# GpSimd's bias additions over four tiles of tokens, as one operation or as four

## The chip, the core and the metric

The kernel runs on one core of a Trainium2 chip. The core has TensorE (PE, matrix products), VectorE (DVE), ScalarE (ACT), GpSimd (POOL) and SyncE (SP, which issues the DMAs). They share the on-chip memory SBUF; products land in PSUM. The metric is device time in microseconds (us), smaller being better; the median of three runs before the change is 3766.49 us.

## What is computed

Sixteen sequences of 512 tokens with 256 features in fp32 go through six residual blocks. `LN` is a normalization without weights.

```python
x = x + 0.5 * L0_ffn(LN(x))     # stages A: three cycles of a small network that mixes feature halves
x = x + L0_attn(LN(x))          # stage  B: causal attention, 16 heads, rotary parts
x = x + 0.5 * L0_ffn(LN(x))     # stage  C: as A
x = x + 0.5 * L1_ffn(LN(x))     # stage  D
x = x + L1_attn(LN(x))          # stages E, E2: attention with strided keys, then a layer norm, an MLP, a layer norm
x = x + 0.5 * L1_ffn(LN(x))     # stage  F

def L1_ffn(x):                  # 256 -> 64 -> 64 x 16 -> 64 -> 256
    h = relu((x @ Win + bin_)[..., None] * W1 + b1)
    return ((h * W2).sum(-1) + b2) @ Wout + bout
def L1_attn(x):
    h = layer_norm(x + attention(x), gamma, beta)            # attention ends with @ Wout + bout
    return layer_norm(h + relu(h @ W1 + b1) @ W2 + b2, gamma, beta)
```

The row vectors `bout` (twice), `beta`, `gamma` and `beta + b2` are what the changed operations add or multiply.

## The kernel before

A sequence is held whole in SBUF: `X` is `[128, 3, 4, 256]`, 128 partitions, three sequences in flight (index `c`), four tiles of 128 tokens, 256 features; `XN` beside it has the normalized values and, in stages E and E2, a running sum. `rows` holds the five row vectors of 256, copied to all partitions.

The order of all work is written out by hand in the string `TURN`, a list of steps such as `-1:xt.F`: step `xt` of stage F for the sequence one behind. A turn of the loop takes about 221 us (L1233 of stage F starts at 1680.29 us and again at 1901.31 us) and carries three sequences at different stages; `all_steps` repeats it, with a fill before and a drain behind. Each engine walks the same list of steps and does its own part of each; semaphores (`Signal`, and `full`/`free` counters of the eight PSUM banks) tie them together. Nothing reorders an engine's own sequence.

The steps that matter here:

- `normal` (L808 to L816): VectorE makes `XN` from `X` with four `tensor_scalar` (L815), one for each tile of tokens.
- `xt`: TensorE transposes `XN`, ScalarE copies it to `XT`, and GpSimd's `transposed` adds row vectors. In stages D and F it adds `bout_d` to `X` (L1233); in E it adds `bout_e` to `XN` (L1238) and `beta_r` to `X` (L1239); in E2 it multiplies `XN` by `gamma_r` (L1243), waits for that, and adds `betab2_r` (L1244). In E and E2 it first waits until TensorE has transposed `XN`. VectorE waits on `biased` before it adds a result to the same tile, several steps later.
- `inner` (stages D and F): TensorE makes a product from `XT` and `m_in`, ScalarE makes eight Relus of it (L1172), and VectorE folds them into `G` with one `tensor_scalar` (L921) and seven `scalar_tensor_tensor` (L927). `mout` is TensorE's product from `G`.
- `turn` (stage B): VectorE multiplies with cosines and sines (L865, L866) and shuffles (L868); GpSimd adds the halves (L1254) and rounds to another type (L1259). `content` has GpSimd casts (L1268), copies by ScalarE (L1104, L1108, L1114). `exp` in stage B is followed by GpSimd's causal mask (L1275).
- `tf` (A, C): VectorE's four `tensor_tensor` for each half of the tokens (L824 to L828). `max`: VectorE reduces rows of scores from PSUM (L889). `stats` ends on GpSimd with a power (L1217).
- TensorE's matmuls all carry L465 and its transposes L476, a helper's lines.

Around stage F the list of steps reads (with `1:` a sequence in stage B, `0:` one that enters stage E):

```
1:exp.B.2.0 -1:normal.F 1:turn.B.3.k 1:sum.B.1.3 0:stats.E 1:exp.B.2.1 1:sum.B.2.0 -1:xt.F 1:turn.B.3.q
0:normal.E 1:exp.B.2.2 -1:inner.F 1:content.B.3 1:sum.B.2.1 1:exp.B.2.3 1:sum.B.2.2 1:max.B.3.0 -1:mout.F
```

Of the kernel before, what the change touches and what calls it, by code (L numbers as in the profile page):

```python
# [10 lines left out]
ALU = mybir.AluOpType  # L11
# [3 lines left out]
P = 128  # L15
# [88 lines left out]
def build(nc, ins, out):  # L104
    x_in = ins["L0_attn_x"]
    N, T, C = x_in.shape
    TT, KT = T // P, C // P
    assert T == 512 and C == 256
    x_v = x_in.rearrange("q (t p) d -> q p t d", p=P)
    o_v = out.rearrange("q (t p) d -> q p t d", p=P)  # L110
    _, e_tiles, _ = attention_shapes("E", T)
    E_SLOTS = sum(e_tiles)
    E_SLOT = [sum(min(n, t) for n in e_tiles) for t in range(TT)]
# [5 lines left out]
    with ctx:  # L119
        def sb(name, shape, dt=F32):  # L120
            return ctx.enter_context(nc.sbuf_tensor(name, shape, dt))
# [31 lines left out]
        bout_e, gamma_r, beta_r, betab2_r, bout_d = (rows[:, n, :] for n in range(5))  # L153
# [25 lines left out]
        X = sb("X", [P, CH, TT, C])  # L179
        XN = sb("XN", [P, CH, TT, C])  # L180
# [48 lines left out]
        def steps_of(*names):  # L229
            return [st for st in STEPS if st[0] in names]  # L230
# [24 lines left out]
        biased = Signal("biased", [(e, st[2]) for st in steps_of("xt") for e in biased_in.get(st[:2], [])])  # L255
# [47 lines left out]
        with nc.Block() as block:  # L303
# [38 lines left out]
            for w in range(2):  # L342
                for j in range(4):
                    v = ins["L1_attn_bqkv"][w * C:(w + 1) * C].rearrange("(g h e) -> h e g", h=4, e=HD)[j]
# [74 lines left out]
        def when_full(eng, *key):  # L419
            b, n = J[key]  # L420
            eng.wait_ge(full[b], n)
            return ps[:, b, :]
# [12 lines left out]
        with nc.Block() as block:  # L435

            @block.tensor
            def _(pe):
# [173 lines left out]
                def maxima(s, q, g, m):  # L612
                    keys, _, _ = attention_shapes(s, T)
                    if m == 0:
                        pe.wait_ge(hi_ready.sem, hi_ready.at(s, q, g, contents_in[s][-1]))
                    parts = parts_of((s, q, g), hi=True)
                    rounds = max_rounds(s, g, T)[m]
                    banks = [pair_bank(), pair_bank()]
                    dst = [take(banks[pair], "max", s, q, g, m, pair, width=2) for pair in (0, 1)]
                    for t, first, nk in rounds:  # L620
                        for a, b in parts:
                            for j in range(4):
                                at, step = first[j // 2], keys[4 * g] // keys[4 * g + j]
                                row = slice(ROWS * j, ROWS * j + ROWS)
                                last = mm(dst[j // 2][:, j % 2, at:at + nk[j // 2]], HI[row, a, t * P:(t + 1) * P],
                                          HI[row, b, 0:nk[j // 2] * step:step], (a, b) == parts[0],
                                          s == "E" and (a, b) == parts[-1])
                                if s == "E" and j % 2 and (t, (a, b)) == (rounds[-1][0], parts[-1]):
                                    last.then_inc(full[banks[j // 2]], 1)
                    if s == "B":  # L630
                        for pair in (0, 1):
                            for t, first, nk in rounds:
                                at = first[pair] + t * P
                                for b in range(4):
                                    for n in range(2):
                                        row = slice(ROWS * (2 * pair + n), ROWS * (2 * pair + n + 1))
                                        last = mm(dst[pair][ROWS * b:ROWS * b + ROWS, n, at:at + P], ident_b[row, row],
                                                  mask_q[row, b, :], False, True)
                            last.then_inc(full[banks[pair]], 1)
# [26 lines left out]
                def add_up(s, q, g, kt):  # L666
                    _, tiles, _ = attention_shapes(s, T)
                    if s == "B":
                        pe.wait_ge(masked.sem, masked.at(q, g, kt))
                    for pair in (0, 1):  # L670
                        if s == "E" and kt < tiles[4 * g + 2 * pair]:
                            read_out(pe, "exp", s, q, g, kt, pair)
                    read_out(pe, "v", s, q, 0)
                    b = sum_bank
                    dst = take(b, "sum", s, q, g) if kt == 0 else ps[:, b, :]
                    q0 = kt * P if s == "B" else 0
                    for j in range(4):
                        h = 4 * g + j
                        if kt < tiles[h]:
                            v = VB[:, kt, h, :] if s == "B" else VE[:, E_SLOT[kt] + h, :]  # L680
                            last = mm(dst[32 * j:32 * j + HD + 1, q0:T], v, PR[:, tile_of((s, q, g, kt)), j, q0:T],
                                      kt == 0, kt == tiles[h] - 1)
                    if kt == depth(s, g, T) - 1:
                        last.then_inc(full[b], 1)
                    else:
                        last.then_inc(sum_done.sem, 1)
# [526 lines left out]
            def _(pool):  # L1213
# [2 lines left out]
                    pool.wait_ge(var_ready.sem, var_ready.at(s, q))  # L1216
                    pool.tensor_tensor(rstd[:, c, :], var[:, c, :], neg_half[:], ALU.pow).then_inc(rstd_ready.sem, 1)  # L1217

                def bcast(v):
                    return v.unsqueeze(1).broadcast_to([P, TT, C])  # L1220

                linked = [0]

                def link(ins_):
                    ins_.then_inc(pool_step, 1)
                    linked[0] += 1
                    pool.wait_ge(pool_step, linked[0])

                def transposed(s, q):
                    c = q % CH  # L1230
                    if s in "DF":
                        pool.wait_ge(xn_ready.sem, xn_ready.at(s, q))
                        pool.tensor_tensor(X[:, c], X[:, c], bcast(bout_d), ALU.add).then_inc(biased.sem, 1)  # L1233
                    elif s == "E":
                        pool.wait_ge(xn_ready.sem, xn_ready.at(s, q))
                        for f in range(KT):
                            when_full(pool, "xt", s, q, f)
                        pool.tensor_tensor(XN[:, c], XN[:, c], bcast(bout_e), ALU.add).then_inc(biased.sem, 1)  # L1238
                        pool.tensor_tensor(X[:, c], X[:, c], bcast(beta_r), ALU.add).then_inc(biased.sem, 1)  # L1239
                    elif s == "E2":  # L1240
                        for f in range(KT):
                            when_full(pool, "xt", s, q, f)
                        link(pool.tensor_tensor(XN[:, c], XN[:, c], bcast(gamma_r), ALU.mult))  # L1243
                        pool.tensor_tensor(XN[:, c], XN[:, c], bcast(betab2_r), ALU.add).then_inc(biased.sem, 1)  # L1244

                def rotated(q, g, w):
                    a, b = rope_parts(q)
# [58 lines left out]
                for name, *a in STEPS:  # L1306
                    if name == "h1" and a == ["A", 0, 0]:
                        constants()
                    if name == "stats":
                        power(*a)  # L1310
                    elif name == "latent":
                        power("KV", a[1])
                    elif name == "centre":
                        power("E3", *a)
                    elif name == "xt":
                        transposed(*a)
                    elif name == "turn":
                        rotated(*a[1:])
                    elif name == "content":
                        contents(*a)  # L1320
                    elif name == "exp" and a[0] == "B":
                        causal(*a[1:])
# [61 lines left out]
```

## Time and profile before

| | value |
|---|---|
| median of 3 runs | 3766.49 us (3765.93 to 3772.34) |
| profiled execution | 3778.47 us, its span 3776.5 us |
| TensorE busy | 3513.1 us, 93% |
| VectorE busy | 2296.3 us, 61% |
| ScalarE busy | 1934.1 us, 51% |
| GpSimd busy | 957.0 us, 25%, 1037 instructions |
| chain that ended last | PE 75%, DVE 19%, ACT 3%, issue 2%, POOL 1% |

The profile comes from one execution. Each instruction is named by its line in the kernel, its engine and its output and input tiles. A timeline lists instructions by start, in us from the start of the span, and merges neighbours of one kind; in brackets stands the idle time before, and the work that ended it. An instruction is reported from its issue to its end, so a time during which it is held up by another engine counts as its own. The list of waits adds up the idle time by the one who waits and the one waited for.

### The profile page before, as it was taken

The page shows a single profiled execution, that of the slowest core. Times are in us where ns is not written, and L with a number is a line of the kernel's source. Part 1 is how long each engine was busy: PE and PEld are TensorE (multiplying, and loading weights), DVE is VectorE, ACT ScalarE, POOL GpSimd, SP SyncE. Part 2 cuts the span into 40 slices and gives each one's busy share as a digit, 9 for nine tenths or more (in the row PEclk, how much of TensorE's full clock was granted, in tenths as well). Part 3 has the DMA queues.
Part 4 walks back from the last instruction along what each step waited for, and adds up shares of the span by engine and source line. Part 5 has one row for each costly group of instructions (what it writes and reads, how often), then busy time and mean ns, then how long its engine had stood idle before and what let it go on. Part 6 is the DMA issues. An engine that isn't in the chain of part 4 may idle for free.

```text
span 3776.5 us, 63466 instructions
## 1 busy us (share of the span) xinstructions
PE 3513.1 (93%) x24928; PEld 1994.7 (53%) x24928; DVE 2296.3 (61%) x4778; ACT 1934.1 (51%) x3075; POOL 957.0 (25%) x1037
## 2 busy tenths in 40 slices
PE   5778999999999999999999999999999999999966
PEld 3344555555555555555555555555555565555443
DVE  3446565666756666675666667566666756566442
ACT  2244645546464554646455464645546465554522
POOL 2213132231313223131322313123231313323111
PEclk8798999999999999999999999999999999999977
DMA  3000000000000000000000000000000000000000
GB/s 90 1 1 1 1 1 12 1 12 1 10 3 1 12 1 12 1 7 7 1 12 1 12 1 1 12 1 12 1 12 1 1 12 1 12 1 7 1 6 6
DMA packets 40884, 27.74 MB, mean 7 GB/s; under 512 B 19601, under 2 KB 39697, under 8 KB 40593
## 3 DMA queue, kind: packets, MB, share of 16 engines
q1 hardware_dynamic: 40592, 23.69, 2.2%
q8 instruction: 203, 3.33, 0.4%
q14 instruction: 89, 0.72, 0.1%
HBM read 15.30 MB, written 8.39 MB: 6 GB/s over the span
## 4 chain that ended last, share of the span: by engine, by line
PE 75%; DVE 19%; ACT 3%; issue 2%; POOL 1%; DVEq 0%; ACTq 0%; POOLq 0%
PE ps L465 67%; PE ps L476 7%; DVE G L927 3%; DVE XN L815 2%; DVE stats L806 2%; DVE MX L889 1%; DVE XN L868 1%; DVE MX L883 1%; DVE XN L865 1%; DVE X L969 1%; DVE XN L866 1%; DVE LT L855 1%; DVE mv L796 1%; DVE XN L960 1%; ACT L1146 1%
## 5 line engine op out<-in xcount | busy, mean ns | idle before, releaser
L1146 ACT ACTIVATE PR<-ps 128x1024 f32<-128x1024 f32 (+4 forms) x720 | 540.3, 795 | 604.9 <-PE ps L465 603.4
L465 PE MATMUL ps<-MAT 32*128 32x512 f32 (+5 forms) x4928 | 602.2, 520 | 68.0 <-ACT MAT L1108 52.1
L889 DVE TENSOR_REDUCE MX<-ps 128x2 f32<-128x1024 f32 (+3 forms) x512 | 392.2, 819 | 216.4 <-PE ps L465 214.2
L1217 POOL TENSOR_TENSOR rstd<-var,neg_half 128x4 f32<-128x4 f32 x144 | 150.1, 1042 | 1465.1 <-DVE var L798 1288.9
L465 PEld LDWEIGHTS ps<-MAT 32*128 32x128 f32 (+2 forms) x4928 | 275.7, 203 | 367.0 <-issue 237.5
L883 DVE TENSOR_REDUCE MX<-ps 128x2 f32<-128x1024 f32 (+6 forms) x256 | 219.7, 900 | 299.5 <-PE ps L465 299.5
L465 PE MATMUL ps<-XT,cn_w 128*128 128x256 f32 x1536 | 363.8, 390 | 11.5 <-DVE XT L826 10.8
L465 PE MATMUL ps<-other,cn_w 128*128 128x512 f32 (+2 forms) x1152 | 319.1, 481 | 14.9 <-ACT other L1066 7.6
L465 PEld LDWEIGHTS ps<-XT,cn_w 128*128 128x128 f32 x1536 | 289.7, 194 | 80.3 <-issue 22.4
L1275 POOL TENSOR_SCALAR_AFFINE_SELECT PR<-PR 128x512 f32<-128x512 f32 x256 | 178.9, 699 | 455.5 <-ACT PR L1146 455.1
L1254 POOL TENSOR_TENSOR MAT<-XN 128x512 f32<-128x512 f32 x128 | 163.7, 1279 | 478.4 <-DVE XN L868 478.4
L465 PE MATMUL ps<-HI 32*128 32x256 f32 (+4 forms) x3072 | 218.7, 374 | 45.1 <-DVE MX L889 23.8
L465 PE MATMUL ps<-XT,w_up 128*128 128x512 f32 x512 | 243.3, 610 | 1.0 <-ACT XT L1046 0.9
L815 DVE TENSOR_SCALAR XN<-X,mv,rstd 128x256 f32<-128x256 f32 x384 | 220.3, 635 | 25.3 <-POOL rstd L1217 23.9
L465 PE MATMUL ps<-w_down,other 128*128 128x256 f32 x1024 | 227.4, 380 | 0.0
L824 DVE TENSOR_TENSOR other<-other,XT 128x256 f32<-128x256 f32 x192 | 118.4, 617 | 171.8 <-ACT other L1089 171.8
L465 PEld LDWEIGHTS ps<-HI 32*128 32x128 f32 x3072 | 120.7, 197 | 179.7 <-issue 131.2
L465 PEld LDWEIGHTS ps<-w_down,other 128*128 128x128 f32 x1024 | 193.4, 190 | 33.8 <-issue 7.7
L1268 POOL CAST HI<-MAT 128x512 fp32r<-128x512 f32 (+3 forms) x256 | 156.3, 623 | 198.3 <-ACT MAT L1114 152.0
L1172 ACT ACTIVATE other<-ps,cols 128x512 f32<-128x512 f32 x256 | 174.9, 788 | 58.2 <-PE ps L465 58.2
L465 PE MATMUL ps<-XT,w_qk 128*128 128x512 f32 (+3 forms) x512 | 198.4, 535 | 0.8 <-ACT XT L1049 0.8
L465 PE MATMUL ps<-PR,VB 128*17 128x512 f32 (+3 forms) x2048 | 193.6, 457 | 1.5 <-POOL PR L1275 1.4
(158 smaller groups left out, 5530.7 us busy)
## 6 DMA issues: line engine op xcount, KB each, us to landing
X<-in_L_attn_x SPq DMA_DIRECT2D x16, 512.0 KB, 4.1
out<-X SPq DMA_DIRECT2D x16, 512.0 KB, 2.9
w_up<-in_L_attn_W SPq DMA_DIRECT2D x1, 1024.0 KB, 7.1
w_down<-in_L_attn_W SPq DMA_DIRECT2D x1, 1024.0 KB, 9.0
w_krope<-in_L_attn_W_krope SPq DMA_DIRECT2D x1, 512.0 KB, 4.1
w_qk<-in_L_attn_Wqkv SPq DMA_DIRECT2D x4, 128.0 KB, 4.3
cn_w<-in_L_ffn_cn_w SPq DMA_DIRECT2D x1, 256.0 KB, 4.2
w_qrope<-in_L_attn_W_qrope SPq DMA_DIRECT2D x1, 256.0 KB, 2.9
```

What stands on the lines that cost most here:

```text
L465: return pe.matmul(dst, lhsT, rhs, start=start, stop=stop, skip_group_check=True)
L476: last = pe.transpose(dst[:, t * P:(t + 1) * P], src(t), ident[:])
L815: last = dve.tensor_scalar(XN[:, c, t, :], src[:, t, :], mv[:, c, t, 0:1], rstd[:, c, t:t + 1], ALU.subtract, ALU.mult)
L824: dve.tensor_tensor(WT[:, a, tok], TF[:, a, tok], XT[:, c, 1, tok], ALU.mult)
L883: last = dve.tensor_reduce(MX[:, t0:t0 + len(parts), at], src[:, :, 0:len(parts) * nk].rearrange("p j (t k) -> p t j k", k=nk), AX_X, ALU.max)
L889: last = dve.tensor_reduce(MX[:, t, at], src[:, :, a:a + nk[pair]], AX_X, ALU.max)
L1146: freed(act.activation(PR[0:m, tile_of((s, q, g, kt)), 2 * pair:2 * pair + 2, q0:T], ps[0:m, b:b + 2, 0:T - q0], ACT.Exp, scale=SCALE[s]), ...
L1172: last = act.activation(U[:, area_of[s], j, :], src, ACT.Relu, scale=c_mw1[:, j:j + 1], bias=c_mb1[:, j:j + 1])
L1217: pool.tensor_tensor(rstd[:, c, :], var[:, c, :], neg_half[:], ALU.pow).then_inc(rstd_ready.sem, 1)
L1254: pool.tensor_tensor(dst, a, b, ALU.add).then_inc(rope_sum.sem, 1)
L1268: pool.tensor_copy(HI[:, content_tile((s, q, g), w, hi=True), 0:n], MAT[:, content_tile((s, q, g), w), 0:n]).then_inc(hi_ready.sem, 1)
L1275: pool.affine_select(out=p, in_=p, compare_op=ALU.is_ge, fill=0.0, base=0, pattern=[[0, 4], [1, P]], channel_multiplier=-1).then_inc(maske ...
```

## The change

Each call on all four tiles of tokens, `[128, 4, 256]` with a row vector broadcast over the tiles, becomes four calls on `[128, 256]`. The waits ahead of a call are unchanged, the last of the four carries the semaphore, and the order of steps is as before.

```diff
-                def bcast(v):
-                    return v.unsqueeze(1).broadcast_to([P, TT, C])
-
+                def by_tile(dst, row, op):
+                    for t in range(TT):
+                        last = pool.tensor_tensor(dst[:, t, :], dst[:, t, :], row, op)
+                    return last
+
                 def transposed(s, q):
                     c = q % CH
                     if s in "DF":
                         pool.wait_ge(xn_ready.sem, xn_ready.at(s, q))
-                        pool.tensor_tensor(X[:, c], X[:, c], bcast(bout_d), ALU.add).then_inc(biased.sem, 1)
+                        by_tile(X[:, c], bout_d, ALU.add).then_inc(biased.sem, 1)
                     elif s == "E":
                         pool.wait_ge(xn_ready.sem, xn_ready.at(s, q))
                         for f in range(KT):
                             when_full(pool, "xt", s, q, f)
-                        pool.tensor_tensor(XN[:, c], XN[:, c], bcast(bout_e), ALU.add).then_inc(biased.sem, 1)
-                        pool.tensor_tensor(X[:, c], X[:, c], bcast(beta_r), ALU.add).then_inc(biased.sem, 1)
+                        by_tile(XN[:, c], bout_e, ALU.add).then_inc(biased.sem, 1)
+                        by_tile(X[:, c], beta_r, ALU.add).then_inc(biased.sem, 1)
                     elif s == "E2":
                         for f in range(KT):
                             when_full(pool, "xt", s, q, f)
-                        link(pool.tensor_tensor(XN[:, c], XN[:, c], bcast(gamma_r), ALU.mult))
-                        pool.tensor_tensor(XN[:, c], XN[:, c], bcast(betab2_r), ALU.add).then_inc(biased.sem, 1)
+                        link(by_tile(XN[:, c], gamma_r, ALU.mult))
+                        by_tile(XN[:, c], betab2_r, ALU.add).then_inc(biased.sem, 1)
```

## Rows read from the trace of the kernel before

**Rows 1.** Waits, whole span: waiter <- waited for: total us, times, longest us.
```profile
PE ps L465 <- ACT MAT L1108: 52.1, 14, 3.7
...
PE ps L465 <- DVE G L927: 26.6, 16, 7.1
```

**Rows 2.** Waits of TensorE from 3620 us to the end.
```profile
PE ps L465 <- DVE G L927: 14.2, 2, 7.1
```

**Rows 3.** Timeline, ACT and PE, stage F: start, us, instruction, [idle before <- releaser].
```profile
1681.31 5.47 ACT L1172 ACTIVATE other<-ps,cols 128x512 f32<-128x512 f32 x8 [0.85 <-PE ps L465]
...
1687.90 1.22 PE L465 MATMUL ps<-MAT 32*128 32x128 f32 x8 [3.72 <-ACT MAT L1108]
...
1692.24 3.78 PE L465 MATMUL ps<-m_out,G 128*128 128x256 f32 x8 [0.72 <-DVE G L927]
```

**Rows 4.** Windows: stretch, its length, busy us of engines, granted clock, DMA.
```profile
1688.00:1692.00 4.00, 3.52 (x40) 1.62 (x40) 3.86 (x5) 0.51 (x2) 2.21 (x3) 0.50 0.00 0
```

**Rows 5.** Timeline of VectorE in stage F, single instructions.
```profile
1680.37 2.42 DVE L815 TENSOR_SCALAR XN<-X,mv,rstd 128x256 f32<-128x256 f32 x1
...
1682.71 1.36 DVE L815 TENSOR_SCALAR XN<-X,mv,rstd 128x256 f32<-128x256 f32 x1
...
1683.99 0.82 DVE L815 TENSOR_SCALAR XN<-X,mv,rstd 128x256 f32<-128x256 f32 x1
...
1684.73 0.72 DVE L815 TENSOR_SCALAR XN<-X,mv,rstd 128x256 f32<-128x256 f32 x1
1685.37 0.54 DVE L921 TENSOR_SCALAR G<-other,cols 128x512 f32<-128x512 f32 x1
...
1687.52 1.04 DVE L927 SCALAR_TENSOR_TENSOR G<-other,cols,G 128x512 f32<-128x512 f32 x1
...
1691.43 0.75 DVE L927 SCALAR_TENSOR_TENSOR G<-other,cols,G 128x512 f32<-128x512 f32 x1
```

**Rows 6.** Timeline of VectorE, L815 with GpSimd idle.
```profile
1707.27 1.38 DVE L815 TENSOR_SCALAR XN<-X,mv,rstd 128x256 f32<-128x256 f32 x4 [1.14 <-POOL rstd L1217]
```

**Rows 7.** Timeline of GpSimd in stage F.
```profile
1680.29 2.35 POOL L1233 TENSOR_TENSOR X<-X,rows 128x1024 f32<-128x1024 f32 x1
1682.59 1.33 POOL L1254 TENSOR_TENSOR MAT<-XN 128x512 f32<-128x512 f32 x1
1684.05 0.61 POOL L1259 CAST HI<-MAT 128x512 fp32r<-128x512 f32 x1
1684.62 0.69 POOL L1275 TENSOR_SCALAR_AFFINE_SELECT PR<-PR 128x512 f32<-128x512 f32 x1
```

**Rows 8.** Groups by line and shape, GpSimd: count | busy us, mean ns | idle before.
```profile
L1254 POOL TENSOR_TENSOR MAT<-XN 128x512 f32<-128x512 f32 x128 | 163.7, 1279 | 478.4 <-DVE XN L868 478.4
...
L1233 POOL TENSOR_TENSOR X<-X,rows 128x1024 f32<-128x1024 f32 x32 | 75.3, 2354 | 3.0 <-DVE XN L815 3.0
L1238 POOL TENSOR_TENSOR XN<-XN,rows 128x1024 f32<-128x1024 f32 x16 | 37.8, 2361 | 128.1 <-PE ps L476 128.1
...
L1268 POOL CAST HI<-MAT 128x128 fp32r<-128x128 f32 x16 | 4.7, 292 | 3.9 <-ACT MAT L1114 3.9
```

**Rows 9.** Timeline of GpSimd and VectorE in stage E.
```profile
1698.91 2.36 POOL L1238 TENSOR_TENSOR XN<-XN,rows 128x1024 f32<-128x1024 f32 x1 [8.05 <-PE ps L476]
...
1699.49 0.42 DVE L904 TENSOR_TENSOR ATN<-ps,rden 128x256 f32<-128x256 f32 x1
```

**Rows 10.** Timeline of GpSimd, VectorE and TensorE in stage E2.
```profile
1615.09 2.35 POOL L1244 TENSOR_TENSOR XN<-XN,rows 128x1024 f32<-128x1024 f32 x1
...
1615.50 2.22 DVE L824 TENSOR_TENSOR other<-other,XT 128x256 f32<-128x256 f32 x1 [2.14 <-ACT other L1089]
...
1618.43 0.42 DVE L828 TENSOR_TENSOR XT<-XT,other 128x256 f32<-128x256 f32 x1
...
1621.54 0.95 DVE L889 TENSOR_REDUCE MX<-ps 128x2 f32<-128x768 f32 x1
...
1623.08 0.73 PE L465 MATMUL ps<-HI 32*128 32x128 f32 x16
```

## Prediction of the change's effect on the time

> **What bounds the kernel now.** I read the list of waits first, for TensorE alone, since the table of the page has TensorE busy for 93% of the span and GpSimd for 25%. GpSimd's own work can only cost time where another engine waits for it, and no row of TensorE names an addition of L1233 to L1244. Two rows of that list come once in nearly every turn of the loop: TensorE waits for ScalarE's copy at L1108 (14 times) and for VectorE's G at L927 (16 times, 26.6 us) [rows 1]. Two of the 16 lie in the drain at the end and take 14.2 us [rows 2]; 12.4 us stay for 14 turns, 0.89 us each.
>
> Next I read the timeline of one turn (a turn is 221 us) where these waits lie. TensorE has finished the product of stage F's `inner`, ScalarE makes its eight Relus from 1681.31 to 1686.78 us and the copies behind them, and TensorE starts again at 1687.90 us; it stops once more, 0.72 us, for G, and runs on at 1692.24 us [rows 3]. The granted clock there is the lower of its two levels, 1.2 GHz, after that idle time [rows 4]. The first of the two waits is ScalarE's and nothing of the change touches it. The second is VectorE's, which is busy without a gap from 1680.37 us to the last L927 at 1692.18 us [rows 5].
>
> Why VectorE takes so long is seen when its rows are laid beside GpSimd's. A tensor_scalar of L815 (128x256, both tensors in SBUF) takes 1.38 us for four where GpSimd is idle, a start each 0.34 us [rows 6]. In this place one takes 2.42 us, and its three fellows 1.36, 0.82 and 0.72 us [rows 5]. Each ends 0.14 to 0.15 us after a GpSimd instruction ends: 1682.79 after 1682.64 (L1233), 1684.07 after 1683.92 (L1254), 1684.81 after 1684.66 (L1259), 1685.45 after 1685.31 (L1275) [rows 5, 7]. So one VectorE instruction waits for a whole GpSimd instruction, goes, and the next waits for the next one: the two engines take turns, even where GpSimd's instructions stand back to back. L927 (two inputs in SBUF) suffers too, 1.04 us against 0.75 us [rows 5].
> The Trainium skill's page "SBUF — State Buffer", section "Who interferes with whom", says why: VectorE and GpSimd share a port pair, held for a whole instruction by whoever issues first, and the other blocks fully. The trace agrees (2.42 us against 0.34).
>
> **What the change does, part by part.** 80 additions and multiplications of 128x1024 (32 of L1233, 16 of each of four others) become 320 of 128x256. The trace has none of that size on this engine. The addition of 512 columns takes 1279 ns, that of 1024 takes 2354 ns [rows 8], so 2.10 ns a column and 0.20 us fixed; 256 columns come to 0.74 us. Below, the fixed part can't be less than nothing (0.54 us); above, a whole cast of 128 columns takes 0.29 us [rows 8], so the fixed part is at most that (0.83 us). I take 0.74. Back to back an instruction starts 0.05 us before the one ahead is reported ended (L1254 at 1682.59 against 1682.64) [rows 7], so four pieces take 0.74 + 3 x 0.69 = 2.81 us for 2.35. GpSimd's work grows by 80 x 0.46 = 37 us. It is busy for 25% of the span: this is off the path wherever VectorE is not at the shared port.
>
> Places, one for each call in a turn:
> *Stage D (L1233, 1641.8 us in this turn) and stage E (L1238, L1239).* VectorE runs reductions and operations with PSUM inputs beside them. Such an instruction is not slowed: L904 takes 0.42 us inside L1238 as elsewhere [rows 9]. What queues behind on GpSimd are casts for a `max` that TensorE reaches some 20 us later. Nothing, either way.
> *Stage E2 (L1243, L1244).* L824 is issued 0.41 us into L1244 and takes 2.22 us instead of 0.42 [rows 10]. With pieces, L1244 begins some 0.4 us later, at about 1615.5, and its four pieces alternate with the four VectorE operations of the first half (each piece 0.55 at the port, each operation 0.28 behind it): 4 x 0.83 + 0.14 = 3.46 us from 1615.50, end 1618.97, for 1618.85 now (L828) [rows 10]. The mask of L1275 behind comes 0.2 to 0.9 us later. TensorE uses this work only at the `max` of 1623.08 us, and the last L889 before it ends at 1622.49 [rows 10]: 0.6 us of cover against 0.1 to 0.3 us of delay. Zero; if the cover went, 0.3 us a turn.
> *Stage F (L1233 at 1680.29 us): here the change reaches the path.* Of the delays that VectorE has now, I rebuild each with the rule of turns. Pieces end at 1681.03 and then every 0.74 us (the port is held 0.13 us by VectorE in between, most of it beside the piece's fixed part, as L1254 shows with 1.33 us for 1.28): 1681.77, 1682.51, 1683.25. The four L815 end 0.15 us behind, the last at 1683.40 in place of 1685.45: 2.05 us earlier. But L1254, L1259 and L1275 are still to come, and now they meet G's operations instead of L815. L1254 runs 1683.20 to 1684.53; L921, ready at 1683.33, ends at 1684.82 where it would end at 1683.87: 0.95 us given back. L1259 and L1275 each hold back one L927 by 0.27 us: 0.54 given back. The later casts of L1268 and the mask of L1275 meet L927 as they do now. 2.05 - 0.95 - 0.54 = 0.56 us, less up to 0.1 for one more meeting that falls badly. I take 0.50 us a turn. ScalarE is no new limit: the sixth input of G is there before 1686 us, when the third L927 runs. TensorE has 0.72 us to give in this turn (0.89 in the mean), so all of 0.50 reaches it, and since TensorE is without idle time for the rest of the turn, it stays.
> *Fill and drain.* In the drain VectorE waits for ScalarE ahead of G by more than the gain; nothing.
>
> Sum: 14 turns x 0.50 = 7.0 us. The profiled execution has a span of 3776.5 us and a time of 3778.47 us; by its own measure 3771.5 us. It stands 12 us above the median of the timed runs, 3766.49 us; the gain is taken over to that unchanged: 3759.5 us, 0.19% less.
>
> **The rivals.**
> *(a) The pieces are cheaper than a line through two sizes says.* If the fixed 0.20 us of a piece lies wholly beside its predecessor, four pieces take the 2.35 us of now. VectorE is let in just the same, each of three further waits is 0.15 us shorter, and the gain is 0.50 + 0.45 = 0.95 us a turn, more than TensorE's 0.89 us of waiting: at most 12.4 us, 3754 us. For: L1254 stretched by only 0.05 us with VectorE in between. Against: casts of 128 and 512 columns lie on a line with the same fixed part.
> The Trainium skill's page "GPSIMD Engine Reference", section "Elementwise — side-by-side cycle accounting", gives 2.6 cycles an element at 1.2 GHz, so 2.17 ns, and 4497 ns for 2048 columns, which leaves some 0.06 us of fixed cost; as an estimate by that page four pieces take 2.5 us and this rival is right. The slope of the trace (2.10 ns) agrees with it, the fixed part (0.20 us) does not.
> *(b) GpSimd keeps the port across its pieces.* Then the first L815 waits for all four: 2.81 us in place of 2.35, 0.46 us later, and all behind it too, G included: 14 x 0.46 = 6.4 us, and with the upper bound of a piece (0.83) 3.17 us and 11.5 us: 3773 to 3778 us, slower. It decides from the moment that a following piece takes the port ahead of a waiting VectorE instruction. For: a piece needs no new wait, and starts 0.05 us before its predecessor's end. Against: L1254 also started early and VectorE got in before it, in 14 turns alike.
> *(c) The delays only change their place.* VectorE meets as many GpSimd instructions as it has in its queue, and what L815 gains L921 and L927 lose whole: the rebuilt sum falls from 0.50 to 0 to 0.2 us a turn, 3764 to 3767 us. The sum of GpSimd's work in the place grows by 0.46 us, which speaks for this.
> *(d) TensorE's clock.* If it starts at another moment, the low stretch of its clock falls otherwise on the work; the three runs of before spread over 6.4 us. It shifts any case by a few us either way.
>
> **How the numbers follow.** Forecast 0.50, (a) 0.13, (b) 0.13, (c) 0.24, with (d) inside each. The change can't fail to do what it says, as the instructions are counted in the code. The forecast's own range is 3755 to 3765 us. To hold 8 in 10 the range goes down past (a) and up to the foot of (b): 3750 to 3772 us. A measurement can tell about 0.2%, 7.5 us, which is 3759.0 and 3774.0 us. The forecast lies at that bound, so half of its 0.50 counts as faster, and 0.13 of (a) and 0.05 of the clock: 0.43. Slower is (b), 0.13, and a little of (c) with a bad clock: 0.15. The rest, 0.42, is the same.
>
> **What would show it.** In the profile of after: pieces of 0.74 us (0.54 to 0.83); in stage F four L815 of 0.8, 0.8, 0.8 and 0.8 us instead of the first 2.42; L921 there about 1.5 us in place of 0.54; the last L927 0.5 us earlier against the start of L1233; TensorE's wait for L927 down from 12.4 to some 5 us in 14 turns, that for L1108 unchanged; the turn 0.5 us shorter. If the first L815 still takes over 2.4 us, (b) is right. If L927's wait is unchanged, (c). A new wait of TensorE for L889 or L828 some 10 us after L1243 would show the cover of stage E2 gone.

## The result, and the profile after

The changed kernel takes 3758.63 us (median of 17 runs, 3754.66 to 3761.77), the kernel before 3773.34 us in the same comparison (17 runs, 3765.89 to 3781.89). The ratio is 0.9959, with a 95% interval of 0.9950 to 0.9968: faster by 0.41%. The forecast was 7.0 us or 0.19%, in the same direction, and the medians differ by 14.7 us. The time named, 3759.5 us, lies within 1 us of the measured one by luck: the median of before came out 7 us higher here than the 3766.49 us that it was reckoned from, and the gain 8 us larger than forecast.

The page of the changed kernel (busy us, share of the span, instructions; PEld is TensorE's weight loading, which overlaps its products):

```profile
span 3753.3 us, 63754 instructions
PE 3497.1 (93%) x24928; PEld 1986.9 (53%) x24928; DVE 2290.7 (61%) x4778; ACT 1934.0 (52%) x3075; POOL 1009.7 (27%) x1325
```

GpSimd has 288 more instructions and 53 us more work (37 us were forecast), and TensorE is busy for 16.0 us less with the same 24928 matmul instructions. The list of waits of the same kernel:

```profile
PE ps L465 <- ACT MAT L1108: 52.1, 14, 3.7
...
PE ps L465 <- DVE MX L889: 32.0, 31, 6.0
PE ps L465 <- DVE G L927: 17.3, 16, 7.1
```

The wait for ScalarE's copy is unchanged. The wait for G is 17.3 us for 26.6 [rows 1]; two of its 16 are the drain's, 14.2 us as before [rows 2], so the 14 turns went from 12.4 to 3.1 us. The wait for L889 grew from 30.0 to 32.0 us. 1.1 us of that lie in the first 400 us (27.7 for 26.6 us); not_f below, which leaves stage F's addition whole, has them too (27.6), and f_only has not (26.6). So they come with the pieces of the other stages. The remaining 0.9 us come with stage F's pieces (4.3 us behind that point in the changed kernel and in f_only, 3.4 before and in not_f). In the two profiled executions these waits and TensorE's busy time make up the span: -9.3 + 2.0 - 16.0 = -23.3 us, and the span fell by 23.2 us. The execution of before stands 5 us above its median and that of after 3 us below, so the 16.0 us also hold what one execution of a kernel differs from another.

Stage F of one turn, as [rows 5] and [rows 7] show it of before. The four L815 in this place are those of `0:normal.E`, the step behind `-1:xt.F` in the list; they normalize another sequence and stand in VectorE's queue ahead of G. The timeline of GpSimd, then of VectorE, in the changed kernel. L1228 is now the line of the pieces, L1256 that of the addition of `turn` (before L1254), L1261 the cast (L1259), L1277 the mask (L1275).

```profile
1671.71 0.73 POOL L1228 TENSOR_TENSOR X<-X,rows 128x256 f32<-128x256 f32 x1
1672.40 0.77 POOL L1228 TENSOR_TENSOR X<-X,rows 128x256 f32<-128x256 f32 x1
...
1673.86 0.78 POOL L1228 TENSOR_TENSOR X<-X,rows 128x256 f32<-128x256 f32 x1
1674.60 1.31 POOL L1256 TENSOR_TENSOR MAT<-XN 128x512 f32<-128x512 f32 x1
1676.04 0.62 POOL L1261 CAST HI<-MAT 128x512 fp32r<-128x512 f32 x1
1676.62 1.08 POOL L1277 TENSOR_SCALAR_AFFINE_SELECT PR<-PR 128x512 f32<-128x512 f32 x1
```

```profile
1671.79 0.80 DVE L815 TENSOR_SCALAR XN<-X,mv,rstd 128x256 f32<-128x256 f32 x1
1672.51 0.81 DVE L815 TENSOR_SCALAR XN<-X,mv,rstd 128x256 f32<-128x256 f32 x1
...
1673.97 0.82 DVE L815 TENSOR_SCALAR XN<-X,mv,rstd 128x256 f32<-128x256 f32 x1
1674.71 1.48 DVE L921 TENSOR_SCALAR G<-other,cols 128x512 f32<-128x512 f32 x1
1676.23 0.98 DVE L927 SCALAR_TENSOR_TENSOR G<-other,cols,G 128x512 f32<-128x512 f32 x1
1677.24 1.00 DVE L927 SCALAR_TENSOR_TENSOR G<-other,cols,G 128x512 f32<-128x512 f32 x1
...
1682.19 0.75 DVE L927 SCALAR_TENSOR_TENSOR G<-other,cols,G 128x512 f32<-128x512 f32 x1
```

Read the ends. The first piece ends at 1672.44 us and the first L815 at 1672.59; the second piece at 1673.17 and the second L815 at 1673.32; the fourth L815 ends at 1674.79 us, 3.08 us after the addition's start, where it took 5.16 us. Then L921 meets L1256 and ends 0.28 us behind it: 1.48 us for 0.54. Two L927 meet the cast and the mask. The last L927 ends 11.23 us after the addition's start, against 11.89 before; over the 14 turns it is 11.17 to 11.37 us against 11.88 to 11.98.

TensorE in the same turn:

```profile
1679.33 1.09 PE L465 MATMUL ps<-MAT 32*128 32x128 f32 x8 [3.72 <-ACT MAT L1108]
...
1683.00 3.63 PE L465 MATMUL ps<-m_out,G 128*128 128x256 f32 x8 [0.17 <-DVE G L927]
```

The 3.72 us are those of before, the wait for G is 0.17 for 0.72 us [rows 3].

### The profile page after: what moved, and what is told of

Same layout as the page of the kernel before. It is cut to its first block, busy times and chain, and to the rows that moved or that the text cites. A ratio compares the mean times of both kernels' runs of the same rounds, so it can differ in the third digit from the quotient of the medians.

```text
span 3753.3 us, 63754 instructions
## 1 busy us (share of the span) xinstructions
PE 3497.1 (93%) x24928; PEld 1986.9 (53%) x24928; DVE 2290.7 (61%) x4778; ACT 1934.0 (52%) x3075; POOL 1009.7 (27%) x1325
## 4 chain that ended last, share of the span: by engine, by line
PE 75%; DVE 19%; ACT 3%; issue 2%; POOL 1%; DVEq 0%; ACTq 0%; POOLq 0%
PE ps L465 67%; PE ps L476 7%; DVE G L927 3%; DVE stats L806 2%; DVE XN L815 2%; DVE MX L889 2%; DVE XN L868 1%; DVE MX L883 1%; DVE XN L865 1%; DVE X L969 1%; DVE XN L866 1%; DVE LT L855 1%; DVE mv L796 1%; DVE XN L960 1%; ACT L1146 1%
## 5 line engine op out<-in xcount | busy, mean ns | idle before, releaser
L889 DVE TENSOR_REDUCE MX<-ps 128x2 f32<-128x1024 f32 (+3 forms) x512 | 392.3, 819 | 211.7 <-PE ps L465 209.6
L1277 POOL TENSOR_SCALAR_AFFINE_SELECT PR<-PR 128x512 f32<-128x512 f32 x256 | 177.7, 694 | 429.6 <-ACT PR L1146 429.3
L1256 POOL TENSOR_TENSOR MAT<-XN 128x512 f32<-128x512 f32 x128 | 163.3, 1276 | 478.0 <-DVE XN L868 478.0
L815 DVE TENSOR_SCALAR XN<-X,mv,rstd 128x256 f32<-128x256 f32 x384 | 190.6, 558 | 25.3 <-POOL rstd L1217 23.9
L824 DVE TENSOR_TENSOR other<-other,XT 128x256 f32<-128x256 f32 x192 | 95.4, 497 | 172.9 <-ACT other L1089 172.2
```

What stands on the lines that cost most here:

```text
L815: last = dve.tensor_scalar(XN[:, c, t, :], src[:, t, :], mv[:, c, t, 0:1], rstd[:, c, t:t + 1], ALU.subtract, ALU.mult)
L889: last = dve.tensor_reduce(MX[:, t, at], src[:, :, a:a + nk[pair]], AX_X, ALU.max)
L1256: pool.tensor_tensor(dst, a, b, ALU.add).then_inc(rope_sum.sem, 1)
L1277: pool.affine_select(out=p, in_=p, compare_op=ALU.is_ge, fill=0.0, base=0, pattern=[[0, 4], [1, P]], channel_multiplier=-1).then_inc(maske ...
```

## The experiments

The rival explanations at the start: **P**, one VectorE instruction at a time waits for one GpSimd instruction at the shared port, and this reaches TensorE in stage F alone; **Q**, the gain comes from stage E2's shorter block of L824, or from D and E. Behind them stands the part that is no wait: TensorE's 16 us of busy time. Ratios are to the kernel before in the same comparison. All kernels compute the whole of what is asked; some do useless work besides. A diff shows the line that matters, cut out of its surroundings.

**Stage F alone, and everything else alone**

```diff
# f_only: four pieces in F, whole in D, E, E2; not_f: the other way round
-by_tile(X[:, c], bout_d, ALU.add)
+by_tile(X[:, c], bout_d, ALU.add, 1 if s == "D" else 4)     # number of pieces; not_f: 4 if s == "D" else 1
```

> Only stage F's addition is in four pieces; D, E and E2 as before. Theory P (VectorE and GpSimd take turns at the shared SBUF port, and it reaches TensorE only in stage F): the whole effect of the change, ratio 0.996 (0.995 to 0.997), TensorE's wait for G about 0.17 to 0.4 us a turn. Rival Q (the gain comes from the shorter block of L824 in stage E2, or from E and D): ratio 1.000.

> D, E and E2 in four pieces, stage F's addition whole. Theory P: ratio 1.000 within 0.001, TensorE's wait for G still 0.7 to 1.5 us a turn, although L824 in stage E2 is held for under 1.1 us instead of 2.2. Rival Q: the effect of the change, ratio 0.996.

Measured: f_only 3757.36 us, ratio 0.9949 (0.9935 to 0.9963); not_f 3773.3 us, ratio 0.9998 (0.9989 to 1.0008). The wait for G, in f_only and then in not_f:

```profile
PE ps L465 <- DVE G L927: 17.7, 16, 7.1
```

```profile
PE ps L465 <- DVE G L927: 27.3, 16, 7.1
```

In not_f no L824 takes over 0.95 us (before up to 2.22), and the time doesn't move: a block of VectorE that is shortened off the path is worth nothing. Q falls; within the intervals the whole effect is stage F's 16 calls. These two profiled executions have nearly one mean granted clock (0.949 and 0.948 of full speed), as that of before has not (0.944). Between them the wait for G differs by 9.6 us, TensorE's busy time by 4.9 us (3500.5 and 3505.4) and the span by 15.5 us. Here the wait is the larger part.

**Two pieces, and eight**

```diff
# f_halves: two calls of 128x512 in stage F; f_eighths: eight of 128x128
+by_tile(X[:, c], bout_d, ALU.add, 2)     # f_halves
+for t in range(TT):                      # f_eighths
+    for h in (0, 128):
+        last = pool.tensor_tensor(X[:, c, t, h:h + 128], X[:, c, t, h:h + 128], bout_d[:, h:h + 128], ALU.add)
```

> Only stage F's addition, in two pieces of two tiles. Theory P by the rule of turns: pieces of 1.27 us; the first L815 ends at 1.42 us after L1233's place, the second at 2.7, the third waits for L1254 (3.9), the fourth for L1259 (4.6), and L921 meets L1275; G 0.1 to 0.3 us earlier than before, less than half of the 0.54 us that four pieces bring. Ratio 0.998 to 0.999. If the gain came from the first hold alone being shorter (rival: only the longest hold counts), two pieces would bring 1.1 us of the 1.7 us and with it most of the gain: ratio 0.996 to 0.997.

Measured: 3779.94 us, ratio 1.0003 (0.9993 to 1.0014). The wait for G is 26.6 us, that of before. VectorE in f_halves, stage F of one turn:

```profile
1679.82 1.33 DVE L815 TENSOR_SCALAR XN<-X,mv,rstd 128x256 f32<-128x256 f32 x1
1681.08 1.36 DVE L815 TENSOR_SCALAR XN<-X,mv,rstd 128x256 f32<-128x256 f32 x1
1682.36 1.36 DVE L815 TENSOR_SCALAR XN<-X,mv,rstd 128x256 f32<-128x256 f32 x1
1683.64 0.81 DVE L815 TENSOR_SCALAR XN<-X,mv,rstd 128x256 f32<-128x256 f32 x1
1684.37 0.85 DVE L921 TENSOR_SCALAR G<-other,cols 128x512 f32<-128x512 f32 x1
...
1690.87 0.75 DVE L927 SCALAR_TENSOR_TENSOR G<-other,cols,G 128x512 f32<-128x512 f32 x1
```

The longest L815 fell from 2.42 to 1.36 us, and G is complete 11.88 us after the addition's start (1679.74 us), as before: the piece that one L815 is spared, L815, L921 and a later cast's L927 pay. This is rival (c) of the prediction in its pure form. The rule of turns had put the four L815 right; of the expected 0.1 to 0.3 us at G nothing was left.

> Only stage F's addition, in eight pieces of 128 columns. By the rule of turns the four L815 end 2.1 us after the first piece starts, and G some 2 us earlier than before, for the later pieces meet L927 at little cost; but GpSimd's casts of L1268 behind come about 1 us later, and TensorE gets a new wait for them of about 0.5 us a turn ahead of max, in the place of its wait for G. Ratio 0.997 to 1.000, no better than four pieces. Rival (smaller is simply better for VectorE, GpSimd has time to spare): ratio 0.992 to 0.995, like the early addition.

Measured: 3754.17 us, ratio 0.9955 (0.9939 to 0.9972). The waits of TensorE in f_eighths (L1285 is the casts' line there, L1268 of before):

```profile
PE ps L465 <- POOL HI L1285: 21.0, 23, 2.4
...
PE ps L465 <- DVE G L927: 14.2, 2, 7.1
```

The wait for G is gone from all 14 turns, and 14 new waits for GpSimd's casts stand in its place, 11 us in all (10.1 us in 9 before). The eight pieces end 4.62 us after the first one starts, the four L815 take 1.90 us together, and the last L927 ends 9.90 us after the addition's start, 2 us earlier than before:

```profile
1673.59 4.62 POOL L1246 TENSOR_TENSOR X<-X,rows 128x128 f32<-128x128 f32 x8
```

```profile
1673.67 1.90 DVE L815 TENSOR_SCALAR XN<-X,mv,rstd 128x256 f32<-128x256 f32 x4
```

The mechanism is as expected. The time is below the expected range, and the ratio can't be told from that of four pieces.

**The whole addition at another moment**

```diff
# f_early; f_early_four has all additions in four pieces besides
-                    elif name == "xt":
+                    elif name == "normal" and a[0] == "F":
+                        transposed(*a)
+                    elif name == "xt" and a[0] != "F":
                         transposed(*a)
```

> Stage F's addition whole, but issued at the step normal.F, some 6 us earlier on GpSimd, where VectorE is at PSUM operands and statistics; all else as before. Theory P: no L815 is held for 2.4 us, G is ready before TensorE gets to it, its wait for G in the 14 turns is gone (12.4 us less than before, 0.2 us a turn less than after), ratio 0.994 to 0.996, faster than the pieces. If the size of GpSimd's instruction as such were what counts and not where it meets VectorE: no gain, 1.000.

> As f_early, and all additions in four pieces. By theory P the pieces have nothing left to bring once the addition of stage F is away from L815: ratio to before the same as f_early, 0.990 to 0.991. If smaller pieces help in the other stages too, 0.989 or less; if GpSimd's longer work costs, 0.992.

Measured: f_early 3740.57 us, ratio 0.9904 (0.9891 to 0.9918); f_early_four 3739.36 us, ratio 0.9917 (0.9902 to 0.9932); the two medians stand 1.2 us apart. VectorE in f_early, stage F, and below it GpSimd's addition:

```profile
1665.49 0.48 DVE L815 TENSOR_SCALAR XN<-X,mv,rstd 128x256 f32<-128x256 f32 x1
1665.89 1.35 DVE L815 TENSOR_SCALAR XN<-X,mv,rstd 128x256 f32<-128x256 f32 x1
...
1668.54 0.53 DVE L921 TENSOR_SCALAR G<-other,cols 128x512 f32<-128x512 f32 x1
```

```profile
1659.90 2.37 POOL L1236 TENSOR_TENSOR X<-X,rows 128x1024 f32<-128x1024 f32 x1 [0.23 <-DVE XN L815]
```

The addition has 128x1024 again and takes 2.37 us, but VectorE is at operations with a PSUM operand, a shuffle and statistics, and none of them is longer than elsewhere (L865 0.68 us, the shuffle 0.74). The other three instructions of GpSimd still meet the L815, which take 3.13 us in all for 5.08. G is complete before TensorE comes; only the drain's 14.2 us of waiting are left. So the size of GpSimd's instruction costs only in the place where it meets VectorE, and once it is out of the way the pieces bring nothing that these runs can tell. The gain is 0.96%, against 0.51% for f_only in the same comparison, and beyond the expected range (0.994 to 0.996). It is also more than the wait: 12.4 us of waiting went, and the span fell by 38.7 us, since TensorE's busy time fell by 28.5 us (3484.6 for 3513.1 us) and the wait for L889 grew by 2.3 (32.3 for 30.0).

**What is in the clock's part**

In the kernel before, TensorE's granted clock falls to the lower level in each of the 14 turns around the end of its 3.72 us of idle time (from 1.6 us ahead of it to 1.0 us behind), and in each a second time some 20 us later, in the turn shown after it has been busy for over 5 us without a gap. The windows of before, one turn (columns: stretch, length, busy us of PE, PEld, DVE, ACT, POOL, clock as a share of 2.4 GHz, DMA):

```profile
1908.00:1912.00 4.00, 2.93 (x40) 1.31 (x40) 3.86 (x5) 1.53 (x4) 2.52 (x3) 0.73 0.02 6
1912.00:1916.00 4.00, 2.74 (x7) 2.20 (x8) 3.93 (x5) 0.00 (x0) 0.00 (x0) 0.50 0.00 0
...
1920.00:1924.00 4.00, 4.00 (x63) 2.72 (x59) 2.57 (x6) 1.14 (x3) 3.76 (x4) 1.00 0.43 144
1924.00:1928.00 4.00, 4.00 (x22) 3.75 (x21) 2.49 (x11) 0.00 (x0) 1.58 (x2) 0.86 0.02 5
1928.00:1932.00 4.00, 4.00 (x18) 1.59 (x18) 1.18 (x4) 0.67 (x4) 0.00 (x0) 0.50 0.00 0
```

In the changed kernel the second fall is missing in three turns of 14. One of them, from the end of the first low stretch on:

```profile
1041.00:1236.00 195.00, 192.62 (x1370) 107.48 (x1366) 125.06 (x265) 115.07 (x178) 51.90 (x67) 1.00 0.00 1
```

That turn lasts 217.98 us (from `mout` to `mout`), its neighbours 220.1 and 220.6. In the kernel before no turn of the 13 is shorter than 220.62. Five kernels look for what decides it, and a sixth moves the idle time. All six are below.

```diff
# f_early_pad: f_early, two useless products ahead of mout in stage F. before_pad: the kernel before, one product of 192 columns
+if s == "F" and n == 0:
+    for _ in range(2):
+        mm(dst[:, 0:C], ident[:], m_out[:])
+    pe.wait_ge(g_ready.sem, g_ready.at(s, q))
# before_fill, after_fill, early_fill: seven useless products in the 3.72 us, ahead of exp.B.2.3
+if (s, g, kt) == ("B", 2, 3):
+    for _ in range(7):
+        mm(ps[:, spare, 0:C], ident[:], m_out[:])
```

> As f_early, with two more products of 128x256 on TensorE ahead of mout in stage F (overwritten at once): TensorE is busy about 0.9 us where the kernel before waits 0.72 us for G. f_early's turns are 2.9 us shorter than those of before, only 0.9 us of it the wait for G; the rest lies in shorter stretches of the low clock. Theory H1 (the low stretch grows with TensorE's idle time ahead of mout): the low stretches stay short as in f_early, the turn is 0.9 us longer than f_early's, ratio 0.993 to 0.995. Theory H2 (what counts is at which moment the turn falls on the clock's changes, whoever fills the time): the low stretches are those of before, and the ratio is 0.999 to 1.001.

> The kernel before (whole addition, in its old place), with one more product of 128x192 on TensorE (overwritten at once) ahead of mout in stage F, in the 0.72 us where it waits for G. G comes no earlier. H1 (TensorE's idle time there lengthens its low clock): the wait for G falls to about 0.2 us, the low stretches shrink towards those of after, and useless work makes the kernel faster, ratio 0.995 to 0.998. H2 (idle time there has no part in it): ratio 1.000 to 1.002, low stretches as before.

Measured: f_early_pad 3751.96 us, ratio 0.9949 (0.9936 to 0.9963), its turns 0.89 us longer than f_early's and still 2.0 us shorter than those of before. The time spoke for H1, the low stretches only in part: 10 of its 14 turns have a second one, for 4 in f_early and 14 in before. before_pad didn't bear H1 out: ten runs of one program gave 3738 to 3742 us five times, at a mean granted clock of 0.959 to 0.960, and 3769 to 3772 us five times, at 0.945. Its ratio, 0.9958 (0.9929 to 0.9986), is the mean of two times. Its profile is of the second kind; of the first there is none. So one program, with the same work, differs by 30 us from run to run together with its clock, and neither H1 nor H2 says which of the two it will be.

> The kernel before, with seven products of 128x256 that nothing reads, ahead of exp.B.2.3, in the 3.72 us where TensorE waits for ScalarE's copy of L1108. If that idle time is what brings the clock down, the stretch behind it runs at the upper clock: 3 to 5 us a turn less, TensorE's work ahead of mout takes 1.8 us instead of 3.6, and its wait for G grows to about 2.5 us (G doesn't come earlier): ratio 0.985 to 0.995. If the clock falls all the same: 1.000 to 1.003.

> The changed kernel with the same filling. If the clock stays up, TensorE now waits for G throughout, and all that VectorE gains in stage F reaches it: 0.6 us a turn, 8 to 9 us, ratio to before_fill 0.9975; that is the direct part of the change without the clock's part. If the clock falls all the same: the ratio of the change itself, 0.996.

> The early addition with the same filling: G comes some 2.8 us earlier than before, TensorE hardly waits for it. If the clock stays up: no low stretch in a turn, the fastest of all, ratio to before 0.975 to 0.985. If the clock falls all the same: 0.990 to 0.993.

Measured: before_fill 3765.35 us, ratio 0.9989 (0.9977 to 1.0001); after_fill 3743.52 us, 0.9933 (0.9916 to 0.9950); early_fill 3750.29 us, 0.9952 (0.9934 to 0.9969). The wait for G in before_fill and in after_fill (L933 there):

```profile
PE ps L465 <- DVE G L933: 43.8, 16, 7.1
```

```profile
PE ps L465 <- DVE G L933: 33.8, 16, 7.1
```

With the idle time filled TensorE does its work ahead of `mout` at the upper clock and in before_fill waits 2.11 us for G in a turn (2.5 was expected); but then the clock falls in or behind that wait instead. The time, 0.9989, is neither of the two that were expected. In after_fill, which waits 1.40 us for G in each turn, 4 of the 14 turns have no low stretch at all. The pair gives the change once more: G 10.0 us less, L889 5.2 us more, TensorE's busy time 16.6 us less (3516.6 for 3533.2), -21.4 us, and the spans differ by 21.3 us. The wait for G gives 10.0 us, as 8 to 9 were expected, but half of it is lost at L889 (4.8 us are left); the expected ratio of the two, 0.9975, missed the clock's part again (3743.52 / 3765.35 = 0.9942). early_fill was to be the fastest, or at 0.990 to 0.993; it is neither, and slower than f_early by 10 us. The 52.0 us of waiting for L1108 are filled down to 7.0 us, but TensorE is busy for 44.7 us more and waits for VectorE's reductions for 11.0 us more (43.3 for 32.3): -45.0 + 44.7 + 11.0 = +10.7 us, spans +10.4. Of the filling's own cost the clock gives back little: no wait for G is left in the 14 turns, and still each turn has a low stretch, now some 20 us behind the filling.

```diff
# f_early_content: f_early with two steps of TURN exchanged
--1:inner.F 1:content.B.3
+1:content.B.3 -1:inner.F
```

> As f_early, with the step content.B.3 ahead of inner.F, so that ScalarE's two copies no longer wait behind eight Relus. Expected: TensorE's idle time of 3.72 us a turn (its wait for L1108) is gone or under 1 us; G comes 1.2 us later than in f_early and TensorE waits 1 to 2.5 us for it instead. If TensorE's idle time there is what brings its clock down, the low stretches shrink too: ratio 0.97 to 0.985. If the clock falls whatever it does: 0.982 to 0.987 from the wait alone, with the low stretches as in f_early.

Measured: 3742.19 us, ratio 0.9923 (0.9908 to 0.9938). The wait for L1108 is gone, and one for ScalarE's exponentials has come in its place:

```profile
PE ps L465 <- ACT PR L1146: 68.3, 23, 4.2
```

It was 9.6 us in 9. The ratio lies in neither expected range (0.97 to 0.987 together); it can't be told from that of f_early_four in the same comparison (0.9917). The eight Relus now stand ahead of the exponentials: the idle time was moved, not removed, and the mean clock stayed as it was (0.954, f_early 0.956). So this run can't tell what the idle time does to the clock.

## Why the prediction was right, and where it was short

*What bounds the kernel, and the rule of turns.* Right. The two waits of TensorE, their cause, and one VectorE instruction held by each GpSimd instruction are what f_only, not_f and f_early show. The Trainium skill's page "SBUF — State Buffer", section "Who interferes with whom", states the exclusive hold for a whole instruction, for VectorE's two-port modes and for two SBUF inputs, and the trace agrees: L815 takes 2.42 us beside the whole addition and 0.80 us beside the first piece. That the engines take turns even between instructions that stand back to back comes from the rows alone.

*The size of a piece.* 0.74 us was expected, 0.73 us was measured where nothing holds it and 0.77 with L815 in between. Rival (a), the cheap piece, falls: four take 2.92 us in stage F and 2.78 us where VectorE leaves the port alone, not 2.35. In stage E2, between the L824 to L828, a piece takes 0.90 to 1.00 us and four 3.60 us, which is most of why GpSimd's work grew by 53 us and not by 37. The fixed cost of 0.06 us that the prediction worked out from the Trainium skill's page "GPSIMD Engine Reference", section "Elementwise — side-by-side cycle accounting", doesn't hold here; it is what its 4497 ns leave after a rounded 2.6 cycles an element. The line through two sizes of the trace gives 4.50 us for the same 2048 columns, and 0.74 us for a piece.

*Stages D, E, E2 at nothing.* Right within the interval: not_f, 0.9998. The waits of TensorE for L889 and for casts are 1.3 us longer there.

*Stage F, 0.50 us a turn.* L815 at 0.80 to 0.82 us, L921 at 1.48 (1.5 expected), two L927 held. In the turn shown G came 0.66 us earlier against the addition, and over the turns 0.5 to 0.8 us earlier. The rebuilt sum was 0.56; the 0.1 us that was taken off it for one more bad meeting didn't come. TensorE's wait for G fell by 9.3 us in 14 turns, 0.66 us each, for 0.50 forecast. The 2.0 us for L889, at nothing in the forecast, bring it to 7.3 us, so that this near agreement with 7.0 is in part two errors against each other.

*Rival (b)*, GpSimd keeping the port over its pieces: excluded by the first L815 at 0.80 us. *Rival (c)*, delays that only change their place: not for four pieces, but exactly for two. It was one split away.

*Rival (d), the clock: the term that was mis-sized.* It was taken as a shift of a few us either way, the same in every case, and left out of the sum. In the profiled pair it is 16.0 us of TensorE's busy time, more than the direct part; with it left out of the sum the forecast gain is half of the measured one. In the timed runs it is less. The mean granted clock of each run allows a comparison at one clock, of the 17 runs of after with 51 runs of before from the other comparisons: at 0.951 runs of before take 3762.6 to 3762.8 us, runs of after 3754.7 and 3755.2; at 0.947, 3772.1 to 3774.9 against 3761.7 to 3761.8. So the change is worth 8 us where both had the better clock (0.949 to 0.951), near the 7.3 us of the waits, and 12 us at 0.947. The rest of the 15 us between the medians fits with how often the clock is low: runs of before are at 0.944 or 0.945 in 17 cases of 51, and runs of after never below 0.947. This is a comparison of runs, not an experiment on the clock. The spread of the three runs of before, 6.4 us, was the sign in hand: it was one program, and its runs differed by nearly the forecast gain.

*What stays open.* Why the second low stretch of a turn comes or stays away. Idle time just ahead of `mout` isn't it alone: before_pad doesn't wait for G in its 14 turns and goes both ways, early_fill has neither this wait nor the 3.72 us and has a low stretch in every turn, and after_fill waits 1.40 us for G in every turn and has none in four.

## What to carry to other kernels

Where two engines share a port, lay their timelines side by side and look whose instructions end just behind whose. Here each instruction of the one was held by one of the other, so what counted was how long each holder was, which instructions came next to be held, and whether that path reaches the engine that bounds the kernel. Moving the work of the engine with time to spare to a moment when its neighbour was at PSUM and at statistics brought nearly twice what cutting it in four brought in the same comparison (0.96% for 0.51%), and made the cutting needless; cutting in two brought nothing. A gain of a few tenths of a per cent that shortens a repeated turn can also change how TensorE's clock falls on it, and here this part was as large as the rest. Compare TensorE's busy time at the same number of instructions, and the granted clock of several runs of each kernel, before believing a mechanism's size.

## What the runs showed of the hardware that was not expected

One program on one core, before_pad, runs at either of two mean clocks, 0.945 or 0.959 to 0.960, with 30 us (0.8%) between, and nothing in between in ten runs. TensorE's granted clock also falls where it has been busy without a gap (1.00 at 1920 to 1924 us, 0.50 at 1928 to 1932 us in the kernel before, with 4.00 us of 4.00 busy in each window between). And useless work in an idle gap can take time or give it: seven products a turn made f_early slower (ratio to before 0.9952 for 0.9904), and the changed kernel faster, as far as two comparisons can be set side by side (0.9933, 0.9916 to 0.9950, for 0.9959, 0.9950 to 0.9968).
